# A decoder layer with a soft mixture of experts: column logits per token tile in full precision

## What was changed

The logits of the slots and of the tokens are multiplied in full fp32 instead of as split parts, one token tile at a time; `xt3` and `slot_t` are single fp32 tensors. The maxima over the first token tile are taken and scaled as soon as its logits are there, and the maximum of the second tile is combined with them. The first dispatch (pair 0) stays in fp32, and so does its fill. `copy_logits(0)` and `(1)` move behind the other copies, and `hidden(0)` waits for two copied logits instead of four. The numbers of `keep_warm` products change.

```diff
-    slot_t = keep.halves("slot_t", [P, C, E * SLOTS])
+    slot_t = keep.sb("slot_t", [P, C, E * SLOTS])
+    keep.at = slot_t_at + 2 * HK * D * 4
...
+    first_disp = after.sb("first_disp", [P, T, 2 * SLOTS])
...
-    xt3 = third.halves("xt3", [P, C, S])
+    xt3 = third.sb("xt3", [P, C, S])
...
-                nc.scalar.copy(disp.hi[:, j % RING], bank[4 + j % 2].rearrange("p (t n) -> p t n", t=T)).then_inc(disp_hi, 1)
+                nc.scalar.copy(first_disp[:] if j == 0 else disp.hi[:, j % RING], bank[4 + j % 2].rearrange("p (t n) -> p t n", t=T)).then_inc(disp_hi, 1)
...
             col_exponentials(0)
-            copy_logits(0)
             col_exponentials(1)
-            copy_logits(1)
             split_dispatch(0)
             col_exponentials(2)
             split_dispatch(1)
             col_exponentials(3)
+            split_dispatch(2)
             copy_inputs(0)
-            split_dispatch(2)
             copy_logits(2)
             copy_logits(3)
+            split_dispatch(3)
+            copy_logits(0)
+            copy_logits(1)
             copy_inputs(1)
-            split_dispatch(3)
...
-            split_xt3(0)
             routed(1)
-            split_xt3(1)
-
+
+
+            def half_of(j, t):
+                return bank[j].rearrange("p (s n) -> p s n", s=2)[:, :, t * P:(t + 1) * P]
+
+            def first_maximum(j):
+                dve.wait_ge(half_psum, j + 1)
+                nc.vector.tensor_reduce(half_max[:, j, :], half_of(j, 0), AX.X, ALU.max, negate=True).then_inc(half_max_ready, 1)
+
+            def scale_first():
+                dve.wait_ge(half_max_ready, EP)
+                nc.vector.tensor_tensor(half_max[:], half_max[:], slot_inv[:].rearrange("p (j s) -> p j s", s=2), ALU.mult).then_inc(half_max_ready, 1)
 
             def col_maximum(j):
                 dve.wait_ge(col_psum, j + 1)
-                nc.vector.tensor_reduce(raw_max[:, j, :], bank[j].rearrange("p (s n) -> p s n", s=2), AX.X, ALU.max, negate=True).then_inc(raw_max_ready, 1)
+                nc.vector.tensor_reduce(raw_max[:, j, :], half_of(j, 1), AX.X, ALU.max, negate=True).then_inc(raw_max_ready, 1)
                 dve.wait_ge(raw_max_ready, j + 1)
-                nc.vector.tensor_tensor(col_max[:, j, :], raw_max[:, j, :], slot_inv[:, 2 * j:2 * j + 2], ALU.mult).then_inc(col_max_ready, 1)
+                dve.wait_ge(half_max_ready, EP + 1)
+                for s in range(2):
+                    m = nc.vector.scalar_tensor_tensor(col_max[:, j, s:s + 1], raw_max[:, j, s:s + 1], slot_inv[:, 2 * j + s:2 * j + s + 1], half_max[:, j, s:s + 1],
+                                                       ALU.mult, ALU.min)
+                m.then_inc(col_max_ready, 1)
...
+            for j in range(EP):
+                first_maximum(j)
+            scale_first()
             col_maximum(0)
             col_maximum(1)
             col_normalise(0)
             col_maximum(2)
             col_normalise(1)
-            split_dispatch(0)
             col_maximum(3)
...
-            routed_t(0)
-            keep_warm(11, bank[7])
-            routed_t(1)
-            keep_warm(3, bank[1])
-
-
-            def col_logits(j):
-
+            def col_logits(j, t):
+
+                if t:
+                    pe.wait_ge(half_max_ready, j + 1)
                 for s in range(2):
-                    e, to = 2 * j + s, bank[j][:, s * S:(s + 1) * S]
-                    slots = slot_t[:, :, e * SLOTS:(e + 1) * SLOTS]
-
+                    e, to = 2 * j + s, bank[j][:, s * S + t * P:s * S + (t + 1) * P]
                     for c in range(C):
-                        nc.tensor.matmul(to, slots.hi[:, c], xt3.hi[:, c], start=(c == 0), stop=False)
-                        nc.tensor.matmul(to, slots.lo[:, c], xt3.hi[:, c], start=False, stop=False)
-                    if (j, s) == (0, 0):
-                        pe.wait_ge(xt3_lo, T)
-                    for c in range(C):
-                        m = nc.tensor.matmul(to, slots.hi[:, c], xt3.lo[:, c], start=False, stop=(c == C - 1))
-                m.then_inc(col_psum, 1)
+                        m = nc.tensor.matmul(to, slot_t[:, c, e * SLOTS:(e + 1) * SLOTS], xt3[:, c, t * P:(t + 1) * P], start=(c == 0), stop=(c == C - 1))
+                m.then_inc(col_psum if t else half_psum, 1)
...
-                        m = split_matmul(nc, bank[6 + j % 2][:, c * 2 * SLOTS:(c + 1) * 2 * SLOTS], xn3_split[:, t, c * P:(c + 1) * P], disp[:, j % RING, t, :],
-                                         t == 0, t == T - 1)
+                        to, rows = bank[6 + j % 2][:, c * 2 * SLOTS:(c + 1) * 2 * SLOTS], slice(c * P, (c + 1) * P)
+                        if j == 0:
+                            m = nc.tensor.matmul(to, xn3[:, t, rows], first_disp[:, t, :], start=(t == 0), stop=(t == T - 1))
+                        else:
+                            m = split_matmul(nc, to, xn3_split[:, t, rows], disp[:, j % RING, t, :], t == 0, t == T - 1)
...
-            pe.wait_ge(xt3_hi, T)
-            col_logits(0)
-            col_logits(1)
-            col_logits(2)
+            routed_t(0)
+            keep_warm(2, bank[7])
+            pe.wait_ge(xt3_ready, 1)
+            col_logits(0, 0)
+            col_logits(1, 0)
+            col_logits(2, 0)
+            routed_t(1)
+            col_logits(3, 0)
+            pe.wait_ge(xt3_ready, T)
+            col_logits(0, 1)
+            col_logits(1, 1)
+            col_logits(2, 1)
+            col_logits(3, 1)
+            keep_warm(2, bank[7])
             transpose_dispatch(0)
-            col_logits(3)
+            keep_warm(4, bank[7])
             transpose_dispatch(1)
...
                 if e == 0:
-                    pe.wait_ge(log_ready, EP)
+                    pe.wait_ge(log_ready, 2)
```

More of the change, by code:

```diff
@@ L226, in decoder_layer @@
     xl, xn3 = third.sb("xl", [P, T, D]), third.sb("xn3", [P, T, D])
-    xt3 = third.halves("xt3", [P, C, S])
-    raw_max, col_max, col_sum, col_inv = (third.sb(n, [P, EP, 2]) for n in ("raw_max", "col_max", "col_sum", "col_inv"))
+    xt3 = third.sb("xt3", [P, C, S])
+    half_max, raw_max, col_max, col_sum, col_inv = (third.sb(n, [P, EP, 2]) for n in ("half_max", "raw_max", "col_max", "col_sum", "col_inv"))
     token_max, comb_inv, one_zero = third.sb("token_max", [P, T]), third.sb("comb_inv", [P, T]), third.sb("one_zero", [P, 2])
@@ L254, in decoder_layer @@
     k2_psum, k2_ready, v2_psum, v2_ready = sems("k2_psum k2_ready v2_psum v2_ready")
-    slot_sq, slot_root, slot_inverse, raw_max_ready, slot_psum, slot_hi, slot_lo, gamma_scaled = sems("slot_sq slot_root slot_inverse raw_max_ready slot_psum slot_hi slot_lo gamma_scaled")
+    slot_sq, slot_root, slot_inverse, raw_max_ready, half_psum, half_max_ready, slot_psum, slot_ready, gamma_scaled = sems("slot_sq slot_root slot_inverse raw_max_ready half_psum half_max_ready slot_psum slot_ready gamma_scaled")
     s_psum, max_ready, exp_neg_ready, one_ready, exp_ready, rsum_ready, norm_ready, norm_ready_act, pt_psum, pt_ready, pt_ready_act = sems(
@@ L259, in decoder_layer @@
     xt2_psum, xt2_ready, q2_psum, q2_ready, q2_ready_dve = sems("xt2_psum xt2_ready q2_psum q2_ready q2_ready_dve")
-    root_ready, clamped_ready, inv_ready, xl_ready, xn3_ready, xn3_hi, xn3_lo, xt3_psum, xt3_hi, xt3_lo = sems(
-        "root_ready clamped_ready inv_ready xl_ready xn3_ready xn3_hi xn3_lo xt3_psum xt3_hi xt3_lo")
+    root_ready, clamped_ready, inv_ready, xl_ready, xn3_ready, xn3_hi, xn3_lo, xt3_psum, xt3_ready = sems(
+        "root_ready clamped_ready inv_ready xl_ready xn3_ready xn3_hi xn3_lo xt3_psum xt3_ready")
     col_psum, col_max_ready, col_exp_ready, log_ready, col_norm_ready, disp_psum, disp_hi, disp_ready, fill_psum, inp_ready = sems(
@@ L621, in split_xn3, with copy_xt3 @@
                 nc.scalar.copy(xn3_split.hi[:, t, :], xn3[:, t, :]).then_inc(xn3_hi, 1)
-            def split_xt3(t):
+            def copy_xt3(t):
                 act.wait_ge(xt3_psum, t + 1)
                 cols = slice(t * P, (t + 1) * P)
-                nc.scalar.copy(xt3.hi[:, :, cols], bank[6 + t][:, :D].rearrange("p (c n) -> p c n", c=C)).then_inc(xt3_hi, 1)
+                nc.scalar.copy(xt3[:, :, cols], bank[6 + t][:, :D].rearrange("p (c n) -> p c n", c=C)).then_inc(xt3_ready, 1)
             def copy_prob(g):
@@ L639, in slot_squares, with scale_slots @@
                 nc.scalar.activation(square[:], slot_emb[:, e, :], ACT.Square, accum_out=slot_ss[:, e:e + 1]).then_inc(slot_sq, 1)
-            def round_slots(j):
+            def scale_slots(j):
                 act.wait_ge(slot_psum, j + 1)
@@ L646, in round_slots @@
                 for c in range(C):
-                    m = nc.scalar.activation(slot_t.hi[:, c, j * 2 * SLOTS:(j + 1) * 2 * SLOTS], slot_bank(j)[:, c * 2 * SLOTS:(c + 1) * 2 * SLOTS],
+                    m = nc.scalar.activation(slot_t[:, c, j * 2 * SLOTS:(j + 1) * 2 * SLOTS], slot_bank(j)[:, c * 2 * SLOTS:(c + 1) * 2 * SLOTS],
```

(68 more changed lines are left out.)

## The program it belongs to

```python
xn = rmsnorm(x, norm_gamma)
sn = rmsnorm(slot_embeds, slot_norm_gamma)
logits = jnp.einsum('bnd,esd->bnes', xn, sn)
dispatch = jax.nn.softmax(logits, axis=1)              # over the tokens
combine = jax.nn.softmax(logits.reshape(b, n, e * s), axis=-1)
slots = jnp.einsum('bnd,bnes->besd', xn, dispatch)
h = jnp.einsum('besd,edh->besh', slots, w1) + b1[None, :, None, :]
h = jax.nn.gelu(h, approximate=False)
eo = jnp.einsum('besh,ehd->besd', h, w2) + b2[None, :, None, :]
out = jnp.einsum('bmd,bnm->bnd', eo.reshape(b, e * s, DIM), combine)
x = x + out                                            # x entering the block is its layer norm's input
```

## Where the time went without the edit

| | us |
|---|---|
| median of 3 runs | 161.25 (161.02 to 162.65) |
| profiled execution, its own time | 160.47 |
| its span on the slowest core | 158.7 |
| PE (TensorE matmul) busy | 151.0 (95%) |
| PEld (weight load) busy | 132.1 (83%) |
| ACT (ScalarE) busy | 108.8 (69%) |
| DVE (VectorE) busy | 101.6 (64%) |
| POOL (GpSimd) busy | 87.5 (55%) |

### Profiler output for the unedited kernel

The page is one execution under the profiler, slowest core; times in us unless marked ns, Lnnn a source line. Parts: engine busy times, 40 slices in busy tenths (PEclk is TensorE's granted clock), DMA queues, the critical chain, the costliest instruction groups (busy, mean ns, idle before and its releaser), DMA issues.

```text
span 158.7 us, 4019 instructions; the slowest of 8 cores (158.1 to 158.7 us)
## 1 busy us (share of the span) xinstructions
PE 151.0 (95%) x1545; PEld 132.1 (83%) x1545; DVE 101.6 (64%) x239; ACT 108.8 (69%) x341; POOL 87.5 (55%) x78
## 2 busy tenths in 40 slices
PE   7999999999999999997889899999999999999992
PEld 7989777768767876655589799999999999999991
DVE  4386866269558949798764877923775533628941
ACT  3088877989736758697233993499999997889000
POOL 5269445983845613577231002998558998592400
PEclk9999999999999999999999999999999999999998
DMA  4899989940000009899993000589998000000000
GB/s 81 246 307 275 309 272 312 294 153 6 4 0 0 4 21 246 265 294 327 287 328 101 0 0 0 146 249 280 285 315 297 23 4 0 0 0 4 0 31 35
DMA packets 13986, 23.02 MB, mean 145 GB/s; under 512 B 784, under 2 KB 11024, under 8 KB 13840
## 3 DMA queue, kind: packets, MB, share of 16 engines
q1 hardware_dynamic: 13968, 22.77, 47.4%
HBM read 22.51 MB, written 0.26 MB: 144 GB/s over the span
## 4 chain that ended last, share of the span: by engine, by line
PE 79%; DVE 10%; ACT 3%; issue 2%; DVEq 2%; POOL 2%; POOLq 0%
PE banks L1625 18%; PE banks L115 10%; PE banks L116 10%; PE banks L117 10%; PE banks L1297 6%; PE banks L1358 4%; PE banks L1196 4%; DVE neg_max L886 3%; PE banks L1222 3%; PE banks L1255 2%; PE banks L1387 2%; ACT col_prob L740 1%; PE banks L1440 1%; PE banks L1335 1%; PE banks L1210 1%
## 5 line engine op out<-in xcount | busy, mean ns | idle before, releaser
L401 POOL TENSOR_TENSOR prob<-prob,rsum 128x512 f32<-128x512 f32 (+2 forms) x24 | 23.8, 1000 | 18.2 <-DVE rsum L893 14.1
L593 ACT ACTIVATE prob<-banks,neg_max 128x256 f32<-128x256 f32 (+1 forms) x64 | 26.1, 429 | 6.5 <-DVE neg_max L886 6.0
L1125 DVE TENSOR_TENSOR hid_lo<-banks,hid_hi 128x512 fp32r<-128x512 f32 x16 | 11.0, 690 | 19.8 <-ACT hid_hi L801 19.8
L515 POOL TENSOR_TENSOR w_split_lo<-early_w,w_split_hi 128x2048 fp32r<-128x2048 f32 x3 | 14.6, 4878 | 14.4 <-DVE w_split_hi L1119 13.9
L796 ACT ACTIVATE banks<-banks,lasting 128x128 f32<-128x128 f32 x64 | 17.9, 348 | 2.1 <-PE banks L1625 2.0
L886 DVE TENSOR_REDUCE neg_max<-banks 128x2 f32<-128x512 f32 (+1 forms) x24 | 15.5, 672 | 3.5 <-PE banks L1297 2.9
L515 POOL TENSOR_TENSOR w_split_lo<-late_w,w_split_hi 128x2048 fp32r<-128x2048 f32 x3 | 13.7, 4583 | 4.9 <-ACT w_split_hi L788 4.9
L1625 PE MATMUL banks<-inp,late_w 128*128 128x128 f32 x128 | 14.9, 275 | 0.0
L1625 PE MATMUL banks<-inp,early_w 128*128 128x128 f32 x128 | 14.9, 275 | 0.0
L1625 PEld LDWEIGHTS banks<-inp,early_w 128*128 128x128 f32 x128 | 14.6, 192 | 0.0
L1625 PEld LDWEIGHTS banks<-inp,late_w 128*128 128x128 f32 x128 | 14.6, 192 | 0.0
(11 more groups left out here) (188 smaller groups left out, 429.2 us busy)
## 6 DMA issues: line engine op xcount, KB each, us to landing
early_w<-in_w SPq DMA_DIRECT2D x8, 1024.0 KB, 13.6
late_w<-in_w SPq DMA_DIRECT2D x8, 1024.0 KB, 15.0
slot_emb<-in_slot_embeds SPq DMA_DIRECT2D x1, 1024.0 KB, 15.7
b<-in_b SPq DMA_DIRECT2D x1, 1024.0 KB, 7.4
cross_kv<-in_cross_kv SPq DMA_DIRECT2D x1, 641.0 KB, 7.9
cross_q<-in_cross_q SPq DMA_DIRECT2D x1, 641.0 KB, 10.2
values<-in_values SPq DMA_DIRECT2D x1, 384.0 KB, 6.2
out<-in_out SPq DMA_DIRECT2D x1, 384.0 KB, 8.8
```

The costliest lines, as they stand in the source:

```text
L401: nc.gpsimd.tensor_tensor(rows, rows, along(rsum[:, g % ROWS, own], "p (s a) -> p s a", (P, own.stop - own.start, size), a=1), ALU.mult).t ...
L515: nc.gpsimd.tensor_tensor(part.lo[:], w2_of(e), part[:].hi_value(), ALU.subtract).then_inc(w2_lo, 1)
L593: m = nc.scalar.activation(prob[:, r, s * size:(s + 1) * size], score_bank(g)[:, s * size:(s + 1) * size], ACT.Exp, bias=neg_max[:, r, s:s ...
```

## On the chip

The kernel now needs 1.1% less time.

The changed kernel took 159.96 us (median of 4 runs, 159.7 to 160.11). Against the kernel before it has a ratio of 0.9893, with an interval of 0.9848 to 0.9938: faster by 1.1%, or 1.7 us of 161, with bounds of 1.0 and 2.5 us. The two medians alone differ by 1.3 us; one of the three runs before took 162.65 us and weighs on the ratio. Runs in a slower state, over 1.5% above the fastest of their kernel with a lower granted clock on some cores, are left out of all medians and ratios here. The profiled execution took 159.98 us, its slowest core 158.2 us.

A forecast was written before the change was run, and what follows sets the result against it. TensorE was taken as the limit from about 96 us, so the start of hidden(0) counts: 2.2 us earlier, plus 0.1 us for the slot splits. 161.25 - 2.3 = 158.95 us; predicted 159.0 us, between 157.6 and 160.7.

The forecast's parts named there:

- the largest term of the sum: Between second xn3 and first exponentials: these start after the first column maximum at 84.5 us instead of 85.72, winning 1.2 us.
- the price of a full-precision product: Logits on TensorE: 0.11 us per 128-column product, so 1.8 us for the second tile, 0.45 us before the first maximum.
- Early maxima: VectorE ahead of the first exponentials: four half reductions of about 0.41 us each, ended at 83.7 us, first column maximum 84.5.
- Moved copies: ScalarE between the exponentials: moving the logit copies wins up to 0.7 us more; the late copies hide under hidden(0).
- Full-precision first fill: Fill 0, ahead of hidden(0): no rounded split and four products in place of twelve win some tenths of a us.
- From the first exponential on: Stretch to hidden(0), 9.8 us: gains from copies and first fill, part given back by nearly full ScalarE and VectorE.
- The splits of the slots: Slot splits removed, beside the chain before hidden(0): counted as worth 0.1 us.
- The feared clock loss: Before the first transposes: TensorE idles 1 to 2 us, clock halves for some 4 us, giving 163 us; slower by over 1%: 0.07.

## Review

### Why the prediction was right in direction and wrong in its largest term

**The outcome.** The kernel became 1.1% faster (ratio 0.9893, interval 0.9848 to 0.9938; 159.96 us), by rather less than the forecast 2.3 us. Main cause: the stage from the second `xn3` (the normalised tokens of tile 1) to the first expert product, hidden(0), became 1.1 us shorter, 14.6 to 13.5 us on every core, and the 62.2 us behind it stayed as they were. Two parts make it up, in about equal shares. Taking the copies of the logits out from between the exponentials is worth 0.5 us when done alone in the kernel before (stage 14.1 us), and undoing it alone in the changed kernel costs 0.7 us (stage 14.2 us). The new logits, made per token tile in full precision and all ahead of the first transposes, are worth the other part: with the old logits put back, everything else kept, the stage took 14.1 us, 0.6 us more.

The time fell into the forecast range of 157.6 to 160.7 us although the largest term of the sum, 1.2 us for an earlier first exponential, brought 0.15 us. That is in part the width of the range.

**The step that failed: the price of a full-precision product.** The prediction divided the 3.57 us of hidden(0) by the 32 rows of the trace and took 0.11 us for a product of 128 columns. But hidden(0) makes only 2 x 4 x 2 = 16 products: the trace shows every such product as two matmuls. One costs 0.22 us. The logits of both tiles are 32 products, 64 rows of 0.112 us, so 7.1 us of TensorE (the rows on the chain are 2.94 and 4.47 us), where the rounded ones took 48 x 0.12 = 5.8 us. The prediction had 1.8 us for the second tile; it was 3.6 us, and as much again for the first. The first tile's logits run on past the moment at which `xn3` of tile 1 is ready: it is written by 82.94 us, and its transposes come at 83.52 us. Behind them the last pair of the first tile and the first pair of the second stand before the first maximum, 16 rows and 1.8 us, where the prediction had counted 0.45 us for one pair. The Trainium skill, in "FP8 and Floating Point Precision" under "TensorE Precision Notes", says that true FP32 makes four passes through the array; the trace agrees: 0.22 us for 128 columns against 0.12 us for one rounded product of 256, which is 3.7 times as much per column.

So the first exponential, forecast 1.2 us sooner, came 3.87 us after the start of `xn3` in place of 4.02. With half of the logit products left out, which gives them the length that the prediction had counted, it came at 3.2 us and the stage fell by the same 0.7 us to 12.8 us. That is the larger part of what was missing, shown. The last 0.4 us to the forecast first exponential are small operations on VectorE that the sum had too short: from the end of the half maxima to the first joined maximum it had 0.8 us, and in the kernel with half of the products it took 1.3 us.

**Early maxima: wrong as a reason.** The earlier first exponential was to come in good part from half maxima taken early. Without them, with one maximum of 0.69 us per pair, the stage took 13.63 us. They are worth 0.16 us. By the traces, what helps in the new logits is their order: half of the work is done while TensorE waits for the second tile (it made 22 rows of warming products there before), the pairs of the second tile then come 0.9 us apart instead of 1.44 us, and none is left to stand between the first and second transposes, where the logits of pair 3 held the second transposes up for 0.4 us. This is argued from the traces. No run changed the order alone, and rounded logits in the new order were not tried, so it is not shown that full precision is needed for the win.

**Moved copies: right.** Up to 0.7 us were forecast and 0.5 to 0.7 us measured. The moved copies did hide under hidden(0), which nothing delayed: it was still followed by 62.1 to 62.3 us.

**Full-precision first fill: too high.** Some tenths were forecast. With the rounded fill put back the stage took 13.61 us (ratio 0.9914 to the kernel before), so the fill is worth 0.14 us. Its four products took 1.73 us, not less than the twelve rounded ones (12 x 0.12 = 1.4 us), and the subtraction that it saves on VectorE would hold the fill back by only 0.1 us.

**From the first exponential on: the number was right, one of its reasons was not.** 9.8 us were forecast to hidden(0), 9.6 us measured, 10.6 us before. The copies carried their share. The rest was to come from the first fill, less something for full VectorE and ScalarE, and came mostly from the logits of pair 3 being out of the way, which the prediction did not name. That the sum met the number there was luck.

**The splits of the slots: right as far as it can be seen.** They were put at 0.1 us. The way to `xn3` has medians over the cores of 74.8 to 74.9 us in the three kernels that split the slots. In the four with unsplit slots where at most one core lost over 1 us on this way it is 74.6 to 74.8 us. So they are worth 0.1 to 0.2 us, within the scatter of single cores.

**The feared clock loss did not come.** The strongest way to a slower kernel was said to be that TensorE, with fewer warming products, idles for 1 to 2 us before the first transposes and falls to half its clock. The granted clock was 1.00 in every window of the stage. TensorE did not idle before the first transposes, since the products were twice as long as counted; and where it did idle, 1.48 us with half of them left out, the clock stayed at 2.4 GHz there too.

### What to carry to other kernels

Count the products in the program before a price per product is taken from a row: in full fp32 the trace shows two matmuls for one, so a sum over rows divided by their number is half the price. Work that nothing waits for soon, such as a copy kept for much later, delays everything behind it when it stands between two links of a chain: here two such places of 0.7 us each cost 0.5 to 0.7 us of the stage. Moving it behind them was about half of the gain, with the arithmetic unchanged. To start an operation on half of the data is worth what it takes out of the way of others, and the extra small operations that join the halves can eat what the shorter one saves.

### What the runs showed of the hardware

- The profile shows one full-precision (fp32) product as two matmuls: 16 products of 128 columns are 32 rows and 3.57 us, 0.22 us each, and the first fill's 4 products of 256 columns are 8 rows and 1.73 us, 0.43 us each. An fp32 transpose of 128x128 is one row of 0.11 us.
- A rounded (fp32r) product of 128 columns is not cheaper than one of 256: in the kernel before 14 products on `zeros_rounded` of 128 columns took 1.78 us, the last one 0.28 us of it, (1.78 - 0.28) / 13 = 0.115 us each, and those of 256 columns come 0.12 us apart. Three rounded products per tile of 128 tokens would be an estimated 0.35 us, against 0.22 us measured for one in full precision; over 256 tokens three rounded ones take 0.36 us against 0.43 us. By this estimate full precision costs less TensorE time only because the tiles are taken one at a time. Rounded logits per tile were not tried.
- Three VectorE reductions of 128x256 in a row took 1.12 us, 0.37 us each, a single one 0.42 us; a reduction of 128x512 took 0.69 us. Two operations on 128x1 still took 0.35 us.
- The first product on `xt` started anywhere between 5.9 and 8.0 us in kernels that are the same up to there, often for waits on the first loads such as the 1.4 us shown above. This scatter is larger than the whole effect of the change and hides it in spans of single cores.

The loss of clock that the prediction feared does exist, at another place. In the kernel before with only ScalarE's order changed, one core waited 1.9 us for the first queries:

```profile
7.96 2.07 PE L1222 MATMUL banks<-queries,xt 128*128 128x256 f32 x4 [1.93 <-DMA queries<-in_queries]
```

Its granted clock was 0.50 (1.2 GHz) from 8 to 11 us and 1.00 again from 12 us on. These four matmuls took 2.07 us; on the core of the changed kernel that waited 1.4 us and kept 1.00 they took 1.13 us. The slowed core reached the second `xn3` 76.3 us after its first product, where the median of the cores is 74.8 us, and had a span of 160.5 us, the longest of the eight. So the clock at the start, too, is behind part of the scatter of whole runs.
